# Second attention of a four-block transformer kernel: row scores five heads ahead, value products three heads behind, four buffers of probabilities

**Trace summary.** How to read it: one execution, slowest core, us unless ns; L and a number is a source line. 1 busy time by engine, 2 the same in 40 slices (tenths; PEclk the granted TensorE clock), 3 DMA queues, 4 the chain that set the end, 5 groups by cost and what they waited for, 6 DMA issues and landing times. The chain is left out here.

```text
span 256.4 us, 4228 instructions; the slowest of 8 cores (250.0 to 256.4 us)
## 1 busy us (share of the span) xinstructions
PE 212.7 (83%) x1613; PEld 150.1 (59%) x1613; DVE 181.3 (71%) x383; ACT 95.0 (37%) x152; POOL 35.9 (14%) x37
## 2 busy tenths in 40 slices
PE   8489999994007999999899977998969566999993
PEld 2279999964003656556465633565646342788882
DVE  3569999997787999999996566776674654243342
ACT  2326000131113553535565312345756562233230
POOL 2310000000002000000000002324854561000000
PEclk9979999999556999999999999999985957799999
DMA  6655941000635000000000000045000000000001
GB/s 133 199 135 177 223 135 56 0 3 0 71 89 205 4 3 1 0 3 0 0 1 3 0 5 4 20 116 143 5 3 0 6 1 0 3 0 3 0 3 41
DMA packets 17291, 11.49 MB, mean 45 GB/s; under 512 B 9571, under 2 KB 14835, under 8 KB 17267
## 3 DMA queue, kind: packets, MB, share of 16 engines
q1 hardware_dynamic: 12566, 10.63, 15.3%
q10 hardware_dynamic: 4704, 0.58, 1.4%
HBM read 9.81 MB, written 1.38 MB: 44 GB/s over the span
## 5 line engine op out<-in xcount | busy, mean ns | idle before, releaser
L993 PE MATMUL banks<-row_memory,w_hi 128*128 128x256 f16 (+1 forms) x264 | 56.7, 325 | 0.0
L259 PE MATMUL banks<-w_hi 128*128 128x512 f16 x75 | 25.3, 475 | 22.1 <-PEq L896 17.9
L1019 PE MATMUL banks<-w_hi,arena 128*128 128x256 f16 x192 | 35.1, 273 | 1.4 <-DVE arena L1070 1.3
L993 PEld LDWEIGHTS banks<-row_memory,w_hi 128*128 128x128 f16 x264 | 26.3, 100 | 14.1 <-ACT row_memory L946 0.9
L993 PE MATMUL banks<-row_memory,w_lo 128*128 128x256 f16 (+1 forms) x132 | 32.1, 325 | 0.0
L1070 DVE TENSOR_TENSOR arena<-arena 128x512 f16<-128x512 f32 x24 | 16.5, 688 | 22.0 <-ACT arena L960 22.0
L259 PEld LDWEIGHTS banks<-w_hi 128*128 128x128 f16 x75 | 8.1, 115 | 33.1 <-issue 29.0
L953 ACT ACTIVATE arena<-banks,c_ge 128x512 f32<-128x512 f32 x24 | 16.3, 681 | 28.4 <-PE banks L993 28.4
L396 ACT ACTIVATE w_hi<-wf 128x1024 f16<-128x1024 f32 x12 | 12.7, 1057 | 34.1 <-DVE wf L377 24.4
L654 PE MATMUL banks<-arena,con 128*128 128x128 f32 x208 | 25.0, 275 | 0.0
L654 PEld LDWEIGHTS banks<-arena,con 128*128 128x128 f32 x208 | 24.0, 192 | 0.0
(11 more groups left out here) (169 smaller groups left out, 336.6 us busy)
## 6 DMA issues: line engine op xcount, KB each, us to landing
arena<-in_b_qkv_t SPq DMA_DIRECT2D x1, 1280.0 KB, 6.0
arena<-in_gate_scale_t SPq DMA_DIRECT2D x4, 256.0 KB
arena<-in_up_scale_t SPq DMA_DIRECT2D x4, 256.0 KB
arena<-in_down_scale_t SPq DMA_DIRECT2D x4, 256.0 KB
row_memory<-in_x SPq DMA_DIRECT2D x4, 128.0 KB, 3.4
con<-in_consts SPq DMA_DIRECT2D x1, 512.0 KB, 16.4
row_memory<-in_x_rows SPq DMA_DIRECT2D x1, 512.0 KB, 15.7
xna<-scratch SPq DMA_DIRECT2D x4, 128.0 KB
```

The costliest lines, as they stand in the source:

```text
L259: nc.tensor.matmul(o, w_hi[0][:, F - P:F], w_hi[0][:, F - ROWS:F], start=True, stop=True)
L993: ins = nc.tensor.matmul(o[:, g * rows:(g + 1) * rows][:, cols], w[:, c:c + P], xx[:, kt, cols], start=n == 0, stop=n == 3 * KT - 1)
L1019: ins = nc.tensor.matmul(down_tile(j), v[i % R][:, g * rows + j * P:g * rows + (j + 1) * P], w[:, c:c + D], start=False, stop=end and v is ...
```

**Starting point.**

| what | value |
|---|---|
| time, median of 3 runs | 258.93 us (258.0 to 286.19) |
| the profiled execution's own time | 258.35 us |
| span of its slowest core (core 1) | 256.4 us; the eight cores 250.0 to 256.4 |
| mean granted TensorE clock, core 1 | 0.919 |
| busy over the span: TensorE, its weight loads | 212.7 us (83%), 150.1 us (59%) |
| busy over the span: VectorE, ScalarE, GpSimd | 181.3 us (71%), 95.0 us (37%), 35.9 us (14%) |
| largest wait of VectorE's row maxima (L1536) | 5.4 us in all, ended by the row scores L1400 |

**Computes.**

```python
x = x + _L0_attn_a_ref(_layernorm(x), ...)
x = x + _L0_ffn_ref(_layernorm(x), ...)
x = x + _L0_attn_b_ref(_layernorm(x), L0_attn_b_w_qkv, L0_attn_b_b_qkv)
x = x + _L0_ffn_ref(_layernorm(x), ...)

def _L0_attn_b_ref(hidden_states, w_qkv, b_qkv):   # 4 x 512 x 256, 16 heads of 16
    qkv = jnp.einsum('bsd,ed->bse', hidden_states, w_qkv) + b_qkv
    ...                                            # q, k, v of each head; rotary embedding on q and k
    scores = jnp.einsum('bhqd,bhkd->bhqk', q, k) / norm
    scores = jnp.where(causal, scores, mask_value)
    attn = jax.nn.softmax(scores, axis=-1)
    out = jnp.einsum('bhqk,bhkd->bhqd', attn, v)
    return jnp.transpose(out, (0, 2, 1, 3)).reshape(B, S, D)
```

**Modification.** The row scores and the maxima run five heads ahead of the column scores instead of four, with a prologue of TensorE's stream that is written out: row scores of head 4 before the column scores of head 0, and those of heads 5 and 6 before the column scores of head 2. The value products run three heads behind instead of two. The buffers of probabilities (`PR`) become four. Output banks hold six heads instead of four, and a third one (bank 3) makes it needless to read one before it is written again: three `rows_out`, of 6, 6 and 4 heads, take the place of four. The first two are moved behind the last maxima in VectorE's stream. Their reduction is issued once for each of the two row tiles. The fillers that keep TensorE working (`keep_clock`) go from 14 in the loop to 12.

```diff
-CHUNK = 4
-PR = 3
+CHUNK = 6
+PR = 4
...
-        steps = NH + 2
-
-        FILLED = {2: 4, 4: 2}
-        LEAD = 4
+        steps = NH + 3
+
+        AHEAD = 5
+        PAIRED = 4
...
-            return bank(6 + c % 2)[:, 0:QT * CHUNK * OW].rearrange("p (j n c) -> p j n c", j=QT, c=OW)
+            return bank((6, 7, 3)[c])[:, 0:QT * CHUNK * OW].rearrange("p (j n c) -> p j n c", j=QT, c=OW)
...
                     for n in range(NH):
-                        if n == 1:
+                        if n == 2:
                             pool.wait_ge(s["b_vhi_ready"], 1)
...
                     max_hi(1)
                     probabilities_hi(0)
                     probabilities(1)
+                    probabilities_hi(1)
                     act.wait_ge(s["b_v_out"], 1)
                     act.wait_ge(s["b_heads_set"], 1)
                     nc.scalar.copy(va[:, :, :, 0:HD], vf).then_inc(s["b_vhi_ready"], 1)
-                    probabilities_hi(1)
-                    max_hi(2)
-                    for n in range(2, steps):
-                        if n < NH:
-                            probabilities(n)
-                            if n % 2 and (n + 1) // 2 + 1 < NH // 2:
-                                max_hi((n + 1) // 2 + 1)
-                            probabilities_hi(n)
+                    for n in range(2, NH):
+                        if n % 2 == 0 and n // 2 + 1 < NH // 2:
+                            max_hi(n // 2 + 1)
+                        probabilities(n)
+                        probabilities_hi(n)
...
-                            if n >= 1 and (n >= LEAD or n % 2 == 0 or n == 3):
-
-                                pe.wait_ge(s["b_max_taken"], QT * (n - 1 if n >= LEAD else n - 2) + k + 1)
+                            if n >= 2:
+
+                                pe.wait_ge(s["b_max_taken"], QT * (n - 1 if n > PAIRED else n - 2) + k + 1)
...
-                        if n % CHUNK == 0 and n >= 2 * CHUNK:
-                            pe.wait_ge(s["b_o_read"], n // CHUNK - 1)
...
                     pe.wait_ge(s["b_rope_sum"], 6)
-                    for j in range(2):
-                        project_values(j)
+                    project_values(0)
+                    project_values(1)
+                    row_scores(4)
                     pe.wait_ge(s["b_rope_sum"], 8)
                     column_scores(0)
-                    for j in range(2, RT):
-                        project_values(j)
+                    project_values(2)
                     max_turn(1)
                     column_scores(1)
-                    for n in range(steps):
-                        if n == 0:
-                            keep_clock(bank(3), 2)
-                        if n in FILLED:
-                            keep_clock(bank(3), FILLED[n])
-                        elif n % 2 == 0 and n < NH:
-                            keep_clock(bank(3), 1)
-                        if n % 2 == 0 and 2 <= n and n // 2 + 1 < NH // 2:
-                            max_turn(n // 2 + 1)
-
-                        if n % 2 and n + LEAD < NH:
-                            row_scores(n + LEAD)
-                        if 2 <= n < NH:
-                            column_scores(n)
-                        if n % 2 == 0 and n + LEAD < NH:
-                            row_scores(n + LEAD)
-                        if 0 <= n - 2 < NH:
-                            values(n - 2)
+                    row_scores(5)
+                    project_values(3)
+                    row_scores(6)
+                    keep_clock(bank(3), 3)
+                    max_turn(2)
+                    keep_clock(bank(3), 4)
+                    column_scores(2)
+                    row_scores(7)
+                    column_scores(3)
+                    row_scores(8)
+                    values(0)
+                    for n in range(4, steps):
+                        if n % 2 == 0 and n < NH - 2:
+                            keep_clock(bank(3), 1)
+                        if n % 2 == 0 and n // 2 + 1 < NH // 2:
+                            max_turn(n // 2 + 1)
+                        if n < NH:
+                            column_scores(n)
+                        if n + AHEAD < NH:
+                            row_scores(n + AHEAD)
+                        values(n - 3)
                     keep_clock(bank(0), 6)
...
-                        both = T[:, :, :, 0:2 * HD].rearrange("p j n (x c) -> p (j n) c x", x=2)
-                        nc.vector.tensor_reduce(osc[:].rearrange("p j n c -> p (j n) c"), both, AX.X, ALU.add
-                                                ).then_inc(s["b_o_read"], 1)
...
+                        for j in range(QT):
+                            ins = nc.vector.tensor_reduce(o[:, j], T[:, j, :, 0:2 * HD].rearrange(
+                                "p n (x c) -> p n c x", x=2), AX.X, ALU.add)
+                        link(ins)
...
                     maxima(2)
                     maxima(3)
+                    maxima(4)
                     values_out(range(2))
                     max_lo(1)
+                    maxima(5)
                     values_out(range(2, RT))
-                    for n in range(steps):
-                        if n + LEAD < NH:
-                            maxima(n + LEAD)
-                            if n % 2 and (n + 1) // 2 + 1 < NH // 2:
-                                max_lo((n + 1) // 2 + 1)
-                        if n in (CHUNK + 2, 2 * CHUNK + 2):
-                            rows_out(n // CHUNK - 1)
-                    rows_out(2)
+                    maxima(6)
+                    for n in range(2, NH - 2):
+                        if n % 2 == 0:
+                            max_lo(n // 2 + 1)
+                        if n + AHEAD < NH:
+                            maxima(n + AHEAD)
+                    rows_out(0)
+                    rows_out(1)
                     for n in range(NH - SHARED, NH):
...
-                    rows_out(3)
+                    rows_out(2)
```

More of the change, by code:

```diff
@@ L107 @@
 b_max_in0 b_max_in1 b_kq_ready b_exp_ready b_phi_ready b_plo_ready b_plo_shared b_av_done
-exp_table_asked b_pads_set b_o_read
+exp_table_asked b_pads_set
 """.split()
@@ L1180, in score_base @@
         def score_base(n):
-            return ring * (n % 2) if n < LEAD else 0
+            return ring * (n % 2) if n < PAIRED else 0
         def out_bank(c):
-            return bank(6 + c % 2)[:, 0:QT * CHUNK * OW].rearrange("p (j n c) -> p j n c", j=QT, c=OW)
+            return bank((6, 7, 3)[c])[:, 0:QT * CHUNK * OW].rearrange("p (j n c) -> p j n c", j=QT, c=OW)
         def column_bank():
@@ L1548, in rows_out @@
                     def rows_out(c):
-                        dve.wait_ge(s["b_av_done"], CHUNK * (c + 1))
-                        T = out_bank(c)
-                        link(nc.vector.reciprocal(rec[:], T[:, :, :, 2 * HD]))
-                        both = T[:, :, :, 0:2 * HD].rearrange("p j n (x c) -> p (j n) c x", x=2)
-                        nc.vector.tensor_reduce(osc[:].rearrange("p j n c -> p (j n) c"), both, AX.X, ALU.add
-                                                ).then_inc(s["b_o_read"], 1)
[L1556 to L1560, removed]
+                        size = min(CHUNK, NH - c * CHUNK)
+                        dve.wait_ge(s["b_av_done"], c * CHUNK + size)
+                        T = out_bank(c)[:, :, 0:size]
+                        r, o = rec[:, :, 0:size], osc[:, :, 0:size]
+                        link(nc.vector.reciprocal(r, T[:, :, :, 2 * HD]))
+                        for j in range(QT):
+                            ins = nc.vector.tensor_reduce(o[:, j], T[:, j, :, 0:2 * HD].rearrange(
+                                "p n (x c) -> p n c x", x=2), AX.X, ALU.add)
+                        link(ins)
+                        link(nc.vector.tensor_tensor(o, o, r.unsqueeze(3).broadcast_to([P, QT, size, HD]), ALU.mult))
+                        xo = X[:, 0:QT, c * CHUNK * HD:(c * CHUNK + size) * HD].rearrange("p j (n c) -> p j n c", c=HD)
+                        link(nc.vector.tensor_tensor(xo, xo, o, ALU.add))
                     maxima(0)
```

**Effect.** The kernel now needs 2.9% less time.

The changed kernel takes 251.98 us (median of 5 runs, 251.5 to 252.69) against 259.41 us for the one before (5 runs). The ratio is 0.9711, with a 95% interval of 0.9655 to 0.9768: faster by 2.3 to 3.5%. The prediction had the direction and the range right, and its centre 1.5 us too high.

A forecast was written before the change was run, and what follows sets the result against it. Bound by TensorE, ScalarE close behind; moved output steps save 5.8 us, lead and buffer perhaps 0.5, against 0.5 to 1 for the prologue and a mostly hidden delay: 258.9 - 5.4 = 253.5 us, range 250.3 to 257.3.

The forecast's parts named there:

- a hole of 2.3 us in the stream of maxima: Head loop, first output step, 188.39 to 190.71: no maximum taken for 2.32 us; moving both steps out saves 5.8 us.
- the gap was what lowered the clock: Three pairs from 187.44 to 203.90: if so, they return from 5.49 to 3.54 us each, 5.8 us saved.
- the next row scores wait for the maxima: Head loop, TensorE's in-order stream: row scores wait for the output step; TensorE is busy only 1.07 of 3.00 us.
- the longer lead and the fourth buffer: Head loop: they remove only small waits, perhaps 0.5 us.
- 3.54 us a pair: Undisturbed head loop: a pair of heads takes 3.54 us, bound by TensorE with ScalarE close behind.
- The prologue: Start of the loop: row scores of heads 4 to 6 ahead of column scores cost an estimated 0.5 to 1 us.
- The second output step: Last heads: now of six heads, delays head 13's low parts by up to half its 2.32 us, mostly hidden.
- The strongest way to end slower: Head loop: clock falls anyway with fewer fillers; six pairs at 5.49 us give 264 us; slower by over 2%: 0.06.

**Why the prediction was right, and which term was mis-sized.**

**The main cause.** The forecast was 253.5 us, in a range from 250.3 to 257.3. The kernel became 7.4 us faster (259.4 to 252.0 us) mainly because VectorE's output steps (divide by the sums, add to the rows) no longer stand between the row maxima of two heads. With that part of the change alone the kernel took 253.93 us, 5.5 us less than before (ratio 0.980, 0.976 to 0.984). With everything but that part it took 256.21 us, 3.2 us less than before. Below, "stage" is the stretch from the layer norm ahead of the second attention to that of the next block, as the median over the eight cores, and a "pair" is the time that two heads take in the loop.

**What such a step cost.** The prediction read a hole of 2.3 us in the stream of maxima, followed by TensorE at half clock, and forecast 5.8 us for two of them. With this part alone the three pairs from head 6 to head 12 took 10.90 us instead of 16.46, and the stage fell from 63.0 to 57.1 us, by 5.9 us. That the gap was what lowered the clock stood in the prediction as a condition, and it held: with fillers put into TensorE's two gaps of the kernel before, its clock stayed at 2.4 GHz there and the three pairs took 14.6 us instead of 16.5. So 1.8 us of these pairs was the slow clock and 4.0 us the late maxima.

**Who waited.** The prediction let the next row scores wait for the maxima, and everything behind them. In the kernel before it was the transpose of the maxima (L1409), which stands ahead of the column scores in TensorE's in-order stream. TensorE's timeline of core 1:

```profile
191.78 0.37 PE L1409 MATMUL banks<-con,nmax 128*4 128x128 f32 x1 [1.93 <-DVE nmax L1536]
...
202.64 0.27 PE L1409 MATMUL banks<-con,nmax 128*4 128x128 f32 x1 [1.88 <-DVE nmax L1536]
```

The size came out right all the same, since it was taken from the pace of the pairs and not from this wait, and everything behind is delayed alike. With the new schedule and the output steps put back between the maxima, it was the row scores, with a gap of 2.33 us.

**The mis-sized term: lead and order.** The prediction gave the longer lead and the fourth buffer "perhaps 0.5 us", gave the new order of TensorE's stream nothing, and held 3.54 us a pair to be TensorE's bound. It was not a bound: of 3.00 us TensorE was busy 2.73 and ScalarE 2.41. The cause can be read in the waits of the kernel before from 184 to 187 us, one pair, core 1, and in the starts of its exponentials of heads 6 and 7:

```profile
PEld banks L1398 <- DVE nmax L1536: 0.6, 2, 0.4
ACT arena L1312 <- PE banks L1424: 0.6, 1, 0.6
```

```profile
187.27 0.69 ACT L1312 ACTIVATE arena<-banks 128x640 f32<-128x640 f32 x1
189.37 0.70 ACT L1312 ACTIVATE arena<-banks 128x640 f32<-128x640 f32 x1 [0.65 <-PE banks L1424]
```

In odd steps row scores stood ahead of column scores and waited for maxima; the column scores stood behind them and ScalarE behind those, so that an odd head's exponential came 2.10 us after the even one's. With the column scores first, and nothing else changed beside the moved output steps, it came after 1.37 us; but then the next even head came after 2.50 us, and a pair took 3.87 us. In the whole change a pair takes 2.97 to 3.10 us, with ScalarE busy 2.94 of 3.00 us. So the order shortens the odd heads. What keeps the even ones short as well, the fifth head of lead or the new place of the maxima in ScalarE's stream, is not shown: a lead of five in the old order was not tried, nor was ScalarE's new order with a lead of four.

From the kernel with the output steps moved alone to the whole change the stage fell by 2.7 us (57.1 to 54.35), not 0.5, and every one of the eight cores is below the lowest of the other kernel (54.0 to 56.2 against 56.9 to 58.6). The time fell by 1.95 us, with intervals of the ratios that just overlap. The lag of the value products and the fourth buffer have the smaller part in it: with a lag of two heads and three buffers the pace was 3.03 and 2.97 us for a pair, the stage 55.3 us and the time 252.88 us, 0.9 us more, with one later wait ahead of head 12 as the main difference.

**What stood against it.** The prologue, with row scores ahead of column scores, was put at 0.5 to 1 us; on the slowest cores the stretch up to the first exponential grew by 0.39 us (20.34 to 20.73), and up to head 2's by 0.24. The second output step, now of six heads, was to delay the low parts of head 13 by at most half of 2.32 us. It delays them by about 2.5 us (VectorE was free at 200.48 on core 2 and came to them at 203.00), but most of it was forecast to hide behind the last exponentials, and it does: from the last of them on the stage takes 7.63 us against 7.61.

**The strongest way to end slower** was that the clock falls with fewer fillers. In the changed kernel it stays at full level through the loop on all eight cores, with TensorE busy 3.00 of 3.00 us, and falls only at the tail.

**Parts do not add.** In the stage the output steps alone save 5.9 us and the schedule alone 3.9 us (63.0 to 59.1), 9.8 together, while the whole change saves 8.6. And 8.6 us of the stage are 7.4 us of the time: the slowest core is another one from run to run, and the cores enter the stage up to 6 us apart. That this makes up the difference is likely and not shown.

**What to carry to other kernels.**

In an in-order engine, ask of each helper step who waits for what stands behind it: 2.3 us of output work between two maxima cost 2 us each time, and more through the slower clock behind it, though VectorE as a whole was 71% busy; moving it to where that engine was idle anyway was worth 5.5 us. One more head of lead hid little of such a step here (4.7 of 5.9 us remained), where all heads share one pair of banks at that point. A steady pace is a bound only if some engine is busy nearly all of it; if none is, look for an instruction that could run but stands behind one that waits.

**What the runs showed of the hardware.**

The same kind of gap did not always lower TensorE's clock. In the kernel before, core 1 fell to a granted clock of 0.50 after its first gap, while core 6 kept 1.00 through its own first gap and fell only at the second:

```profile
186.00:189.00 3.00, 1.07 (x13) 0.90 (x14) 2.10 (x6) 0.98 (x3) 0.34 (x1) 1.00 0.00 0
189.00:192.00 3.00, 2.69 (x47) 1.86 (x45) 2.07 (x5) 2.49 (x6) 2.75 (x2) 1.00 0.00 1
```

Its heads 6 to 12 took 14.64 us, the same as with the gaps filled, against 16.4 to 16.6 us on the seven others. Why one core fell after the first gap and another did not is not shown. The Trainium skill (TensorE: Matmul & The Clock Gate, section "What's actually happening") says that the array is throttled to 1.2 GHz by default and that activity releases it to 2.4 GHz. The rows at 0.50 and 1.00 agree with the two levels.

A VectorE operation with two operands from SBUF took far longer beside GpSimd. Two times the same product of 128x128, in the kernel before, core 1, with GpSimd at work and idle:

```profile
189.08 1.27 DVE L1557 TENSOR_TENSOR osc<-osc,rec 128x128 f32<-128x128 f32 x1
...
206.62 0.29 DVE L1557 TENSOR_TENSOR osc<-osc,rec 128x128 f32<-128x128 f32 x1
```

GpSimd was in L1276 from 187.44 to 190.20, and between two of its instructions from 206.66 to 206.90. The long product ended at 190.35, just behind GpSimd's instruction. The Trainium skill (SBUF — State Buffer, section "SBUF: two separate sides") says that VectorE and GpSimd share a port pair as an exclusive lock, which is held for a whole instruction, and that a VectorE operation with two SBUF inputs contends for it with a GpSimd operation that reads SBUF; both the durations and the end agree. About 1 us of the first output step's 2.3 us (1.27 - 0.29) was time beside GpSimd.
